# Reading the first two or three experts of three routed layers one stage earlier, into fixed slots

**Trace summary.** How to read it: one execution, slowest core, us unless ns; L and a number is a source line. 1 busy time by engine, 2 the same in 40 slices (tenths; PEclk the granted TensorE clock), 3 DMA queues, 4 the chain that set the end, 5 groups by cost and what they waited for, 6 DMA issues and landing times. The chain is left out here.

```text
span 2173.8 us, 39669 instructions
## 1 busy us (share of the span) xinstructions
PE 2011.2 (93%) x12648; PEld 1473.2 (68%) x12652; DVE 1037.8 (48%) x2419; ACT 932.5 (43%) x1932; POOL 727.9 (33%) x814
## 2 busy tenths in 40 slices
PE   6799999879999999879999788999999998898998
PEld 5576656642332332469999777999999997565897
DVE  6885844668777775442223164222222221685221
ACT  2422652157777777413333232333333333363232
POOL 0123972410000000314444341333333333784243
PEclk9999999999999999989999988999999999899999
DMA  5003300063111110292122247222212212206511
GB/s 167 20 1 130 128 1 1 1 172 48 44 49 39 38 45 14 94 310 34 31 35 34 58 132 284 36 35 37 32 33 39 35 32 31 67 21 236 164 34 25
DMA packets 125501, 150.45 MB, mean 69 GB/s; under 512 B 28278, under 2 KB 105943, under 8 KB 125389
## 3 DMA queue, kind: packets, MB, share of 16 engines
q1 hardware_dynamic: 94477, 116.41, 16.9%
q0 software_dynamic: 24288, 31.81, 8.9%
q10 hardware_dynamic: 6624, 0.79, 0.3%
HBM read 113.33 MB, written 37.38 MB: 69 GB/s over the span
## 5 line engine op out<-in xcount | busy, mean ns | idle before, releaser
L2049 PE MATMUL banks<-m_rowsT,x_normT 128*128 128x128 f32 x4032 | 475.8, 277 | 4.5 <-DVE m_rowsT L2236 2.4
L2049 PEld LDWEIGHTS banks<-m_rowsT,x_normT 128*128 128x128 f32 x4032 | 465.3, 193 | 21.2 <-issue 4.0
L2058 PE MATMUL banks<-m_w,m_hT 128*128 x2016 | 458.5, 381 | 0.0
L2058 PEld LDWEIGHTS banks<-m_w,m_hT 128*128 128x128 f32 x2016 | 374.4, 191 | 47.5
L2287 ACT ACTIVATE m_hT<-banks,m_bias 128x128 f32<-128x128 f32 x848 | 241.7, 368 | 259.4 <-PE banks L2049 259.4
L2753 ACT ACTIVATE sh_pT<-banks 128x1024 f32<-128x1024 f32 x256 | 250.8, 1024 | 26.4 <-PE banks L2710 26.3
L2236 DVE COPY m_rowsT<-banks 128x256 f32<-128x256 f32 x88 | 37.4, 425 | 441.7 <-PE banks L2040 441.7
L2297 ACT ACTIVATE m_y<-banks,m_weight 128x256 f32<-128x256 f32 x126 | 59.6, 473 | 359.0 <-PE banks L2061 292.0
L2777 DVE TENSOR_REDUCE sh_mhalf<-banks 128x1 f32<-128x512 f32 x308 | 194.2, 683 | 35.5 <-PE banks L2658 35.5
L1964 POOL DMA_INDIRECT scratch_acc<-m_y,m_row_ids x106 | 169.4, 1598 | 121.9 <-issue 63.5
L2221 DVE TENSOR_SCALAR x_normT<-m_w 128x2048 f32 x129 | 158.3, 1227 | 71.4 <-issue 66.7
(11 more groups left out here) (411 smaller groups left out, 2751.9 us busy)
## 6 DMA issues: line engine op xcount, KB each, us to landing
m_w<-L_W SPq DMA_DIRECT2D x32, 1024.0 KB, 9.8
m_w<-L1f_W SPq DMA_DIRECT2D x16, 1024.0 KB, 9.8
a_bt<-bias SPq DMA_DIRECT2D x16, 616.0 KB, 3.8
scratch_parts<-sp_part SPq DMA_DIRECT2D x48, 128.0 KB, 1.9
scratch_rows<-x_norm SPq DMA_DIRECT2D x12, 512.0 KB, 9.7
sh_ks<-scratch_parts SPq DMA_DIRECT2D x93, 64.0 KB, 2.2
sh_qs<-scratch_parts SPq DMA_DIRECT2D x90, 64.0 KB, 2.3
scratch_acc<-x_resid SPq DMA_DIRECT2D x8, 512.0 KB, 2.9
```

What stands on the lines that cost most here:

```text
L2049: mm = pe.matmul(ps[:, H_BANK[u] + f // 4, f % 4 * P:(f % 4 + 1) * P], w1_tile[:, u, k, f * P:(f + 1) * P], rowsT[:, u, k, :], start=(k == ...
L2058: mm = pe.matmul(ps[:, Y_BANK[u], 0:D], hT[:, u, f, :], w2_sb[:, bass.ds(e, 1), f, :], start=(f == 0), stop=(f == FB - 1 and not biased))
```

**Timings so far.**

- median of 3 runs: 2180.47 us (2173.55 to 2181.82)
- the profiled execution's own time: 2175.54 us, span 2173.8 us
- TensorE (PE) busy: 2011.2 us, 93% of the span
- VectorE / ScalarE / GpSimd busy: 48% / 43% / 33%
- mean granted TensorE clock: 0.974 of full speed
- DMA: 150.45 MB, mean 69 GB/s
- routed stages begin at: 912.9, 1289.8 and 1976.2 us

**Task.**

```python
# layer 1 (top 2), h = layernorm(x)
logits = h @ gate_w + gate_b
topv, topi = jax.lax.top_k(logits, TOPK)
gw = jax.nn.softmax(topv, axis=-1)
ew = jnp.sum(jax.nn.one_hot(topi, E) * gw[..., None], axis=1)
hid = jax.nn.relu(jnp.einsum('td,edf->etf', h, W1) + b1[:, None, :])
out_e = jnp.einsum('etf,efd->etd', hid, W2) + b2[:, None, :]
x = x + jnp.einsum('etd,te->td', out_e, ew)
...
# layer 2 (threshold)
probs = jax.nn.sigmoid(x_flat @ Wg + bg)
weights = probs * (probs > THRESHOLD)
...
# layer 3 (top 1)
route = jax.nn.sigmoid(x @ Wr + br)
max_ind = jnp.argmax(route, axis=1)
for e in range(n_experts):
    y = jax.nn.gelu(x @ W1[e], approximate=False) @ W2[e]
    out = out + (max_ind == e)[:, None] * y
out = out * max_prob
```

**Change tried.** A class `Experts` holds all eight experts of a layer at a fixed place in SBUF, expert e in slot 7 - e, so that the first ones lie where the stage in front leaves room. Experts 0 and 1 of layer 1 are read during the last steps of self-attention, experts 0 to 2 of layers 2 and 3 during the cross-attention in front of the routed stage, once the stream has been reloaded. In the routed stage nothing is read ahead of the table's rows, and the next two experts are issued right behind them. The addresses of W1 and W2 are now computed from 7 - e.

```diff
+class Experts:
+    def __init__(self, core, name, layer, w1, w2):
+        self.core, self.name, self.w1_from, self.w2_from, self.base = core, name, w1, w2, 64 * layer
+        slots = core.nc.alloc_sbuf_tensor_at(f"{name}_experts", [P, EXPERTS, 2, KD * FF], F32, offset=EXPERT_BASE)
+        self.w1 = slots[:, :, 0, :].rearrange("p s (k f) -> p s k f", k=KD)
+        self.w2 = slots[:, :, 1, :].rearrange("p s (f d) -> p s f d", d=D)
+        self.kept = 0
+    def keep(self, ctx, until):
+        more = until - self.kept
+        ctx.enter_context(self.core.nc.sbuf_tensor(f"{self.name}_kept{until}", [P, more, 2, KD * FF], F32, side="right"))
+        self.kept = until
+    def fetch(self, sp, e):
+        s, landed = EXPERTS - 1 - e, self.core.expert_in[e % 4]
+        sp.dma_start(self.w1[:, s], self.w1_from[e].rearrange("(k p) f -> p k f", p=P)).then_inc(landed, 16)
+        sp.dma_start(self.w2[:, s], self.w2_from[e].rearrange("(f p) d -> p f d", p=P)).then_inc(landed, 16)
+    def landed(self, sp, e):
+        sp.wait_ge(self.core.expert_in[e % 4], self.base + e // 4 * 32 + 32)
...
 # headed_cross_attention (in front of layer 3's routed stage), SyncE
                 fetch(sp)
+                for g in range(NCH):
+                    sp.wait_ge(arrivals[g], 16 * core.reloads)
+                for e in range(early):
+                    experts.fetch(sp, e)
                 for g in range(NCH):
                     sp.wait_ge(y_sb, 4 * g + 4)
                     core.store_stream(sp, stream, g)
...
 # plain_cross_attention (in front of layer 2's), SyncE
             params.load_parts(sp, b2_split, b2_moved)
+            for g in range(NCH):
+                sp.wait_ge(core.reloaded[g], 16 * core.reloads)
+            for e in range(early):
+                experts.fetch(sp, e)
...
 # routed_layer, SyncE
-            fetch(0)
             for g in range(NCH):
                 sp.wait_ge(tile_normed, 4 * g + 4)
                 sp.dma_start(table[g * CH:(g + 1) * CH, 0:D].rearrange("(t p) d -> p t d", p=P), xn[:, 4 * g:4 * g + 4]).then_inc(stored, 16)
-            arrived(0)
-            fetch(1)
-            fetch(2)
-            for e in range(1, EXPERTS):
+            for e in range(fetched):
+                arrived(e)
+            for e in range(fetched, fetched + 2):
+                experts.fetch(sp, e)
+            for e in range(fetched, EXPERTS):
                 arrived(e)
                 if e + 2 < EXPERTS:
-                    fetch(e + 2)
+                    experts.fetch(sp, e + 2)
...
 # routed_layer, TensorE and VectorE
+        slot_of = lambda e: e * -1 + (EXPERTS - 1)
-                    mm = pe.matmul(ps[:, Y_BANK[u], 0:D], hT[:, u, f, :], w2_sb[:, bass.ds(e, 1), f, :], start=(f == 0),
+                    mm = pe.matmul(ps[:, Y_BANK[u], 0:D], hT[:, u, f, :], experts.w2[:, bass.ds(slot_of(e), 1), f, :], start=(f == 0),
...
-                ins = dve.tensor_scalar(w1_tile[:, u, :, :], w1_sb[:, bass.ds(e, 1), :, :].rearrange("p e k f -> p (e k) f"), 0.0, None, ALU.add)
+                ins = dve.tensor_scalar(w1_tile[:, u, :, :], experts.w1[:, bass.ds(slot_of(e), 1), :, :].rearrange("p e k f -> p (e k) f"), 0.0, None, ALU.add)
...
 # self_attention, SyncE
                     if s + U - 1 < NP:
                         load_stack(s + U - 1)
+                    elif s - (NP - U + 1) < early:
+                        experts.fetch(sp, s - (NP - U + 1))
...
 # program: how many are read early
+            self_attention(core, projections, xn, first_params, dram["scratch_acc"], experts, 2)
+                plain_cross_attention(core, inputs, params, dram["scratch_acc"], experts, 3)
+                headed_cross_attention(..., experts=experts, early=3)
```

More of the change, by code:

```diff
@@ L35 @@
 LONG_SEMS = 226
+EXPERT_BASE = 98272
 ROUND = 12582912.0
@@ L56, in __init__ @@
         self.arrivals = {}
+        self.expert_in = [self.lasting_semaphore(f"expert_in{v}") for v in range(4)]
         self.stream_stored, self.stores = self.lasting_semaphore("stream_stored"), 0
@@ L809, in __getitem__, with headed_cross_attention @@
         return self.loads[n]
-def headed_cross_attention(core, name, w, out, bias=None, arrivals=None, fetch=None, stream=None):
+def headed_cross_attention(core, name, w, out, bias=None, arrivals=None, fetch=None, stream=None, experts=None, early=0):
     nc, dram, ps = core.nc, core.dram, core.ps
@@ L1282, in __getitem__, with plain_cross_attention @@
         return self.loads[n]
-def plain_cross_attention(core, inputs, params, stream):
+def plain_cross_attention(core, inputs, params, stream, experts, early):
     nc, dram, ps = core.nc, core.dram, core.ps
@@ L1781, in _, with routed_layer @@
                                       ALU.subtract, ALU.mult).then_inc(left, 1)
-def routed_layer(core, name, kind, src, stream, func, params, route, w1, w2, ready, last=False):
+def routed_layer(core, name, kind, src, stream, func, params, route, experts, fetched, ready, last=False):
     nc, dram, ps = core.nc, core.dram, core.ps
@@ L1798, in routed_layer @@
         sem = lambda n: core.semaphore(ctx, f"{name}_{n}")
-        w1_sb, w2_sb = sb("w1", [P, EXPERTS, KD, FF]), sb("w2", [P, EXPERTS, FB, D])
+        experts.keep(ctx, EXPERTS)
+        slot_of = lambda e: e * -1 + (EXPERTS - 1)
         biased, affine = params.b1_from is not None, params.affine is not None
@@ L1852, in routed_layer @@
         core.reloads += not last
-        expert_in, experts_ready = [sem(f"expert_in{v}") for v in range(4)], sem("experts_ready")
+        experts_ready = sem("experts_ready")
         g_mm, chain, act_in, act_out, w_done, chosen_done, rank_mm = (
@@ L1895, in _ @@
         def _(sp):
-            def fetch(e):
-                sp.dma_start(w1_sb[:, e, :, :], w1[e].rearrange("(k p) f -> p k f", p=P)).then_inc(expert_in[e % 4], 16)
-                sp.dma_start(w2_sb[:, e, :, :], w2[e].rearrange("(f p) d -> p f d", p=P)).then_inc(expert_in[e % 4], 16)
             def arrived(e):
-                sp.wait_ge(expert_in[e % 4], e // 4 * 32 + 32)
+                experts.landed(sp, e)
                 sp.sem_inc(experts_ready, 1)
-            fetch(0)
             for g in range(NCH):
@@ L2343, in __getitem__, with self_attention @@
         return self.loads[n]
-def self_attention(core, w, acc, params, stream):
+def self_attention(core, w, acc, params, stream, experts, early):
     nc, dram, ps = core.nc, core.dram, core.ps
@@ L2944, in program @@
                 feed_forward_between_norms(core, "f1", feed_forward, projections, ACT.Gelu)
-            self_attention(core, projections, xn, first_params, dram["scratch_acc"])
+            experts = Experts(core, "m1", 0, dram["L1f_W1"], dram["L1f_W2"])
+            experts.keep(first_routed, 2)
+            self_attention(core, projections, xn, first_params, dram["scratch_acc"], experts, 2)
         with first_routed:
-            routed_layer(core, "m1", "top2", xn, dram["scratch_acc"], ACT.Relu, first_params, route, dram["L1f_W1"], dram["L1f_W2"], ready=2)
+            routed_layer(core, "m1", "top2", xn, dram["scratch_acc"], ACT.Relu, first_params, route, experts, 2, ready=2)
         with ExitStack() as routed:
             params = RoutedParams(core, routed, "m2", "a0k", dram["L2_Wg"], dram["L2_bg"], dram["L2_b1"], dram["L2_b2"])
+            experts = Experts(core, "m2", 1, dram["L2_W1"], dram["L2_W2"])
+            experts.keep(routed, 3)
             with ExitStack() as layer:
                 inputs = PlainAttentionInputs(core, layer)
-                plain_cross_attention(core, inputs, params, dram["scratch_acc"])
-            routed_layer(core, "m2", "threshold", x, dram["scratch_acc"], ACT.Relu, params, route, dram["L2_W1"], dram["L2_W2"], ready=0)
+                plain_cross_attention(core, inputs, params, dram["scratch_acc"], experts, 3)
+            routed_layer(core, "m2", "threshold", x, dram["scratch_acc"], ACT.Relu, params, route, experts, 3, ready=0)
         with ExitStack() as routed:
             params = RoutedParams(core, routed, "m3", "q", dram["L3_Wr"], dram["L3_br"])
+            experts = Experts(core, "m3", 2, dram["L3_W1"], dram["L3_W2"])
+            experts.keep(routed, 3)
             with ExitStack() as layer:
@@ L2960, in program @@
                 headed_cross_attention(core, "a3", headed, x, arrivals=core.reloaded, fetch=params.fetch,
-                                       stream=dram["out"].rearrange("b s d -> (b s) d"))
+                                       stream=dram["out"].rearrange("b s d -> (b s) d"), experts=experts, early=3)
             routed_layer(core, "m3", "top1", x, dram["out"].rearrange("b s d -> (b s) d"), ACT.Gelu, params, route,
-                         dram["L3_W1"], dram["L3_W2"], ready=3, last=True)
+                         experts, 3, ready=3, last=True)
 def laid_out(inputs):
```

**Forecast.** The prediction took TensorE, busy 93% of the span, to set the pace in routed tiles, leaving only openings to gain: 2 to 3 us in layer 2, perhaps 1 us elsewhere, about 4 us less; 2177 us, range 2164 to 2187.

**After the run.** About level: a run takes 0.23% less time than it did.

The changed kernel takes 2174.80 us (median of 20 runs, 2168.96 to 2183.48) against 2179.93 us (20 runs) for the kernel before in the same comparison: ratio 0.9977, 95% interval 0.9966 to 0.9987. That is 5.0 us less, between 2.8 and 7.4 us, and within 0.5%.

A forecast was written before the change was run, and what follows sets the result against it.

The forecast's parts named there:

- no change beyond 0.5%: Whole kernel: time stays within 0.5% of the kernel before, chance 0.75; faster by more 0.16, slower 0.09.
- about 4 us less: Whole kernel: 2 to 3 us from layer 2's first gather plus perhaps 1 us in the other layers.
- the openings of layers 1 and 3 stay: Layers 1 and 3, first gather: gate weights still travel in a full stream and land when they did, 0 us.
- 2 to 3 us in layer 2's first gather: Layer 2's opening: the gather, issued near 1326 and used at 1333.66, falls at the stream's new end, saving this.
- the end of the stream, put at 1328: Layer 2: rows and five experts, 12.6 MB at about 370 GB/s, take 34 us, until about 1328.
- put at 955 and 2012: Stream ends: layer 1, 14.7 MB in 40 us, about 955; layer 3, 12.6 MB in 34 us, about 2012.
- up to 7 us each, gather included: Faster case, layers 1 and 3: unhindered gate weights return about 5 us, first gather 2 us; over 0.5% faster, chance 0.16.
- an earlier expert can only shorten the openings: Three routed stages: TensorE, not the experts' arrival, paces the tiles, so early experts gain only in openings, about 4 us.
- the address arithmetic is hidden: TensorE's queue: computing addresses from 7 - e was taken to add no visible time.
- The slower case of 2195 us: Whole kernel: if the address arithmetic shows on TensorE's queue, near 2195 us; slower had chance 0.09.
- six to eight: Stages ahead of the routed ones: six to eight megabytes of early reads, where DMA is nearly idle.

**Why the prediction was right in its time and wrong in its place.**

The prediction said 2177 us, no change beyond 0.5%, and about 4 us less; 2174.8 and 5.0 us were measured. That the change stays within 0.5% follows from the openings of two layers, which the prediction had right; that about 4 us came close is luck, as they come from a place where it expected nothing.

**The main cause.** The change gains in the tiles of layer 3, by ending that layer's stream of experts before its first scatter-add (GpSimd adding a finished tile's rows onto the stream of tokens in DRAM). In the kernel before, the experts were still running at 337 GB/s when it was issued; GpSimd waited 5.47 us for it, the gather of the fifth tile's rows, which comes behind it on GpSimd, was late, TensorE stood idle for 1.81 us, and its next sixteen products took 5.40 us at a granted clock of 0.76 instead of 3.71 us at full clock. With three experts read one stage earlier the stream is over before: wait 3.89 us, idle 0.20 us, and layer 3 takes 2.6 us less from its first W1 product to its last scatter-add (152.24 us instead of 154.84). With layer 3's last expert held back until the first scatter-add, and all else as changed, that stretch took 155.72 us and the kernel 2180.71 us (ratio to before 1.0016, interval 1.0004 to 1.0028), with a wait of 6.11 us, 2.38 us idle and the 5.40 us again. With early reads in layers 1 and 2 alone the ratio was 1.0003 (0.9992 to 1.0015).

**Right: the openings of layers 1 and 3 stay.** An opening is the stretch from a routed stage's first normalised tile to its first W1 product; in layers 1 and 3 its first gather waits for the store of the gate weights. The prediction said that this store would still travel in a full stream of experts and land when it did. After the change it took 15.0 us in layer 1 (15.1 before) at 371 GB/s and 12.9 us in layer 3 (13.0 before) at 377 GB/s; the openings moved by -0.39 us, which a kernel with layer 1's reads as before showed too, and by +0.02 us. That the stream, and nothing in the store itself, makes it slow was shown by holding the experts until it had landed: 3.0 us in both layers, openings 3.6 and 4.3 us shorter, and 2163.14 us in all (ratio 0.9947, 0.9928 to 0.9966). The Trainium skill says in "DMA: Bandwidth & Descriptors", section "Issuing engines are not separate DMA queues", that transfers started by the scalar, sync and gpsimd engines run on the same sixteen transfer engines and interleave. The traces agree: a 64 KB store on ScalarE's queue took 15 us beside SyncE's stream and 3.0 us without it.

**Wrong: 2 to 3 us in layer 2's first gather.** It gave 0.0: the opening took 42.97 us before and 42.98 after. Two things in this step failed. The first is the end of the stream, put at 1328: in the trace it still ran at 360 GB/s from 1328 to 1330 and fell to 108 only from 1332 on, so the first gather, issued at 1328.07, landed after 6.2 us (5.9 before); only the two gathers behind it were quicker, 4.4 and 2.9 us (5.9 and 5.6 before). The ends for layers 1 and 3, put at 955 and 2012, came at about 960 and 2017. The second is taking the distance from the gather's issue to the first turned rows as the transfer's time. In between TensorE works off its 28 filler products (products on the identity that only keep it busy), and the rows' turning follows them with no idle time recorded, before as after. The changed kernel's timeline in layer 2:

```profile
1327.64 8.30 PE L76 MATMUL banks<-ident 128*128 128x256 f32 x28 [1.26 <-DVE m_ids L2245]
...
1335.78 0.38 PE L2074 MATMUL banks<-ident,m_rows 128*128 128x128 f32 x2
```

Before the change the first gather landed at about 1331.8, 1.8 us ahead of the turning at 1333.66, so an earlier landing would have had nothing to give. For the same reason the openings of layers 1 and 3 had little more than TensorE's idle time to give: 3.16 and 3.79 us in the changed kernel, where the prediction counted up to 7 us each, gather included. Holding the experts gave 3.6 and 4.3 us, and in layer 3 1.9 us more in the first tile's W1 products, which took 3.84 us at full clock instead of 5.78 behind the idle time.

**Wrong: "an earlier expert can only shorten the openings".** The prediction saw that no tile waits for an expert, and stopped there. It did not ask what else shares the transfer engines while the experts stream, although it worked out the new end of the stream for each layer (about 2012 us for layer 3; about 2017 in the trace). Set beside the first scatter-add at 2027.31 us in the trace of before, and the last expert's issue at 2022.60, that would have shown the collision and its end.

**Right: the address arithmetic is hidden** (ratio 1.0003, 0.9992 to 1.0015, for the kernel that has it in all layers and no early reads in layer 3). The slower case of 2195 us, for which the prediction gave no working and which lies outside its own range, has no trace in any run. The early reads cost nothing that shows either: the cross-attention stretches that hold them changed by -0.01 and +0.11 us, and from self-attention's last maxima but one to layer 1's first normalised tile it is 79.1 us before and after. They are 4.2 MB ahead of layer 1 and 6.3 MB ahead of layers 2 and 3, not six to eight.

**What stays open.** The trace of one execution each shows 2.6 us, the timing says 2.8 to 7.4. Early reads in layer 3 alone gave 0.9991 (0.9979 to 1.0003), so the timing itself neither proves nor excludes that layer 3 carries all of it. The kernel with layer 3's last expert held back was slower than the changed one by more (8.5 us by the ratios, 5.9 by the medians) than layer 3's 3.5 us, and no run says where the rest comes from. Single executions also differ for reasons that have nothing to do with the change: in two of six profiled executions (the last expert of layer 3 held back, and early reads in layers 1 and 2 alone) plain cross-attention took 52.0 and 51.9 us instead of 48.6: eight products behind an idle time of 2.3 us took 3.78 us instead of 1.99, and the work behind them was late as well. In the first of these the instructions there are those of the changed kernel. And three kernels with the same instructions ahead of layer 1's routed stage reached it after 914.90, 916.61 and 911.78 us. Such differences are as large as what is looked for; a single trace shows where, and only many runs how much.

**What to carry to other kernels.**

When bulk loads are moved earlier, look not only at who waits for the loads but at which small transfers on the critical path share their microseconds: here a 64 KB store of gate weights took 15 us instead of 3, and the wait for layer 3's first scatter-add was 1.6 us longer. Taking two or three experts out of a stream that stayed full did nothing for the gate weights, and helped layer 3's scatter-add because the stream then ended before it; the change with one more wait, which orders the stream behind the gate weights, was 0.53% (about 11.5 us) faster than the kernel before, where the change by itself was 0.23%. But such a wait moves the stream's end: in layer 1 it then met the first scatter-add, whose wait grew from 2.45 to 6.14 us and left TensorE idle for 2.37 us. And read what a gap can give back from TensorE's recorded idle time, not from issue to use: filler products that keep the engine busy set a floor of their own.

**What the runs showed of the hardware.**

In layer 3, idle times of 1.81, 1.86 and 2.38 us of TensorE were each followed by sixteen products in 5.40 us, and the granted clock was 0.76 in the seven microseconds there: the engine was granted part of the time at the lower of its two levels (1.2 instead of 2.4 GHz). Behind idle times of 0.20 us and less the same products took 3.71 us at 1.00. So a wait of two microseconds cost about 1.7 us more than itself, nearly as much again. It does not always: in layer 1 of the kernel that holds the experts until the gate weights have landed, an idle time of 2.37 us was followed by such products in 3.72 us, at 1.00. In plain cross-attention, eight products behind an idle time of 2.3 us took 1.99 us in four of the six profiled executions and 3.78 us in two. No run here tells what decides it.

A scatter-add of 128 rows onto DRAM, from the end of its issue until GpSimd went on, for the first of layer 3: 3.89 and 3.73 us with 30 GB/s moved in the five microseconds from its issue, 5.47 us with the end of the expert stream (337 GB/s), 6.11 us with a whole expert (318 GB/s). For the first of layer 1: 2.45 us with 21 GB/s and 6.14 us with 380 GB/s. That layer 3's takes longer than layer 1's even without experts isn't explained by any run.
